# A fused two-layer LoRA kernel: loads dealt to two queues, a reordered front part and a split product with ppT stationary

## The chip, the cores and the metric

The kernel runs on one core of one Trainium2 chip. A time is the device time of one execution in microseconds (us). Lower is better. All data are float32 in memory.

## The reference, cut to what matters

There are 1024 tokens (32 batch entries of 32) with 512 features, and two layers. Each adds to x an "ffn" of a "cond" of x.

```python
# layer 0
Bx   = x @ B_sel.T ; c = Bx @ A_sel.T                # rank 16, adapter chosen by itok_B_3_7 for each batch entry
p    = softmax(c @ W_router.T); combine = top-2 of p, renormalised      # 8 experts
x    = x + c @ W_base.T + b_base + 2 * sum_e combine_e * (c @ A_e.T) @ B_e.T
# layer 1
lg   = x @ Wr.T + 5 * one_hot(itok_B_0_7)            # 8 experts
g    = softmax over the top 2 of lg
c    = x @ W.T + 2 * sum_e g_e * (x @ A_e.T) @ B_e.T
q    = c @ f1Wr.T                                    # 4 experts, gates: softmax over the top 2 of q
x    = x + 4 * sum_e gate_e * (c @ f1A_e.T) @ f1B_e.T
```

## The kernel before, in words

The tokens are 8 tiles of 128; a half is 4 tiles. Activations are held transposed (features on partitions), so products chain without further transposes. Matrices are merged ahead of the tokens: H = (c0B x) with a mask that keeps the rows of the chosen adapter, M1 = c0A times f0W (so that layer 0's base part is M1 H), and Q = c1W times ppT (so that layer 1's router and A products come straight from x). ppT is the transposed block of f1A and f1Wr, 68 columns (NPP).

Products that need full precision are split: each operand is stored as a high part, rounded to float32r, and a low part, the remainder (`pair`). `split_products` (L776) then issues hi x hi, lo x hi and hi x lo into one PSUM bank: L783, L787 and L791. ScalarE makes the high parts and VectorE the low parts (`low`, L495), which is why nearly all of VectorE's subtractions stand on L498. All transposes go through `transposes` (L768, L773).

Five engines have an order written by hand and meet through semaphores:
- SyncE (SP) issues all loads except those of x0 and x1, which ScalarE issues (L278 to L297, L337, L338), and the stores at the end (L299 to L303). `ld[...]` is the semaphore of each load.
- TensorE's order is L928 to L1023. c0B and tiles x0 to x3 are transposed (`x_tile`, L798), the ids are spread over the partitions by a small product (`spread_ids`, L821), then H of the first half is multiplied (`h0`, L806), f0W is transposed in four chunks (L940), f0A, small (f1A, f1Wr and both routers) and rows (bias and c1Wr) are transposed (L943 to L950), M1 is formed (L954), the narrow product for the router of layer 0 (L961), and so on with x4 to x7, log0, Q (L973), c1BP (L979) and H of the second half (L985). x1T (L855) is the first product that adds to the tokens; log1_part (L865), mid (L878), y_back (L887) and y (L902) or y_stacked (L915) follow for groups of tiles.
- The six PSUM banks for transposes are filled in the order of FILLS (L62): `fill` (L752) waits until the occupant before in that bank has been copied out. SPLITS (L70) is the order in which the high and low parts are counted.
- ScalarE's order is L396 to L475, VectorE's L687 to L748, GpSimd's L309 to L333 (constants, and copies that put the expert axis behind the feature block: `repack`, L325).

VectorE works out mask0 and lang_hit from the ids (L696 to L712) directly ahead of H of the first half (`H_half(0)`, L715), which multiplies the product by the mask (L524). ScalarE casts H in its own `H_half` (L371).

At the end the tokens' transposed sum is turned back by transposes into a PSUM bank and the last product is added there. For tiles 0 to 3 the operand mixedT holds two tiles, one in each half of the partitions, and `y` issues two matmuls of 64 rows for each step, one a tile. Tiles 4 to 7 use stackedT: high part in rows 0 to 63, low part in rows 64 to 127, so that two matmuls of 128 rows are enough (`y_stacked`).

## Time and profile before

| | us |
|---|---|
| median of three runs | 69.61 |
| lowest and highest | 69.27, 70.03 |
| the profiled execution, its own time | 70.26 |
| its span, first to last instruction | 68.5 |
| busy: TensorE, its weight loads | 63.3, 56.3 |
| busy: VectorE, ScalarE, GpSimd | 41.8, 29.9, 4.3 |

The profile is that of one execution. PE is TensorE's matmuls, PEld its weight loads, DVE is VectorE, ACT ScalarE, POOL GpSimd, SP SyncE; a q behind a name is the queue that issues DMAs. L773 is line 773 of the kernel. Times are counted from the first instruction. An operand's name ends in w, c or t for the banks `wide`, `cbank` and `tbank`. A matmul of two float32 operands appears as two instructions.

### The profile page before, as it was taken

How to read it: one execution, taken by the hardware profiler on the slowest of the kernel's cores; microseconds unless marked ns; L12 is line 12 of the kernel's file. 1: busy time of each engine (PE TensorE's matmuls, PEld its weight loads, DVE VectorE, ACT ScalarE, POOL GpSimd, SP SyncE). 2: the span in 40 equal slices, each digit the busy share in tenths (PEclk: the TensorE clock that was granted, in tenths of full speed). 3: DMA queues.
4: the chain of work that ended last, by engine and by line, in shares of the span. 5: the costliest groups of instructions: out<-in, count | busy, mean ns of one | idle time of the engine just before them, and what ended most of it. 6: DMA issues, size and time to landing. Idle time of an engine off the chain costs nothing.

```text
span 68.5 us, 1175 instructions
## 1 busy us (share of the span) xinstructions
PE 63.3 (92%) x406; PEld 56.3 (82%) x406; DVE 41.8 (61%) x176; ACT 29.9 (44%) x65; POOL 4.3 (6%) x17
## 2 busy tenths in 40 slices
PE   3996999899999999999999999999999999999900
PEld 3985999698999998798789999878998896867800
DVE  4205974991469950474779924899588849586120
ACT  0706994990589518678001006103010223759620
POOL 4500000300004600000000000000000000000000
PEclk9999999999999999999999999999999999999999
DMA  0998999999993000000000000000000000164982
GB/s 0 291 365 234 346 333 272 282 415 412 290 259 59 0 0 0 0 0 10 5 0 0 0 0 5 0 0 0 0 0 0 0 10 0 77 230 159 339 327 99
DMA packets 7330, 8.25 MB, mean 120 GB/s; under 512 B 4036, under 2 KB 4296, under 8 KB 7196
## 3 DMA queue, kind: packets, MB, share of 16 engines
q1 hardware_dynamic: 6892, 7.52, 35.0%
q10 hardware_dynamic: 432, 0.66, 2.7%
q8 instruction: 3, 0.05, 0.3%
q14 instruction: 3, 0.02, 0.1%
HBM read 6.07 MB, written 2.10 MB: 119 GB/s over the span
## 4 chain that ended last, share of the span: by engine, by line
PE 76%; DMA 13%; SPq 4%; issue 1%; ACT 1%
PE c L873 16%; DMA f0A_sb<-in_L_ffn_A_dram 13%; PE t L773 8%; PE w L783 5%; PE w L787 5%; PE w L791 5%; PE w L975 5%; PE c L899 3%; PE c L836 3%; PE c L883 3%; PE c L791 3%; PE c L787 3%; PE c L783 3%; PE c L773 3%; PE w L899 3%; PE c L961 1%
## 5 line engine op out<-in xcount | busy, mean ns | idle before, releaser
L873 PE MATMUL c<-Q,xT 128*128 128x204 f32 x64 | 11.9, 337 | 0.0
L873 PEld LDWEIGHTS c<-Q,xT 128*128 128x128 f32 x64 | 10.9, 190 | 0.1
L346 ACT ACTIVATE expd<-shifted 128x32 f32<-128x32 f32 (+2 forms) x8 | 1.8, 222 | 11.6 <-DVE shifted L626 8.7
L646 DVE SCALAR_TENSOR_TENSOR gated<-picked,inv,c 128x128 f32<-128x128 f32 x16 | 4.6, 344 | 0.1
L819 PE MATMUL w<-gatedT 128*128 128x128 f32 x12 | 2.9, 434 | 1.1 <-DVE gatedT L687 1.1
L659 DVE SCALAR_TENSOR_TENSOR xT<-c,bcol,xT 128x512 f32<-128x512 f32 x4 | 2.9, 748 | 1.5 <-PE c L791 1.5
L378 ACT CAST gatedT_hi<-t 128x512 fp32r<-128x512 f32 x2 | 1.2, 586 | 5.9 <-PE t L773 5.9
L975 PE MATMUL w<-ppT,c1W_sb 128*128 128x68 f32 x32 | 3.7, 273 | 0.0
L390 ACT COPY gatedT<-t 128x256 f32<-128x256 f32 (+1 forms) x3 | 1.3, 444 | 5.4 <-PE t L773 5.4
L659 DVE SCALAR_TENSOR_TENSOR xT<-w,bcol,xT 128x512 f32<-128x512 f32 x4 | 3.0, 749 | 1.1 <-PE w L791 1.1
L975 PEld LDWEIGHTS w<-ppT,c1W_sb 128*128 128x128 f32 x32 | 3.7, 192 | 0.0
L819 PEld LDWEIGHTS w<-gatedT 128*128 128x128 f32 x12 | 2.6, 330 | 1.1 <-DVE gatedT L687 1.1
L498 DVE TENSOR_TENSOR xTs_lo<-t,xTs_hi 128x512 fp32r<-128x512 f32 x4 | 2.6, 681 | 0.7 <-ACT xTs_hi L359 0.7
L498 DVE TENSOR_TENSOR gatedT_lo<-t,gatedT_hi 128x512 fp32r<-128x512 f32 x2 | 1.4, 692 | 2.5 <-ACT gatedT_hi L378 2.5
L394 ACT COPY x_sb<-w 128x512 f32<-128x512 f32 x4 | 2.4, 588 | 1.1 <-PE w L925 0.5
L498 DVE TENSOR_TENSOR f0WT_lo<-c,f0WT_hi 128x512 fp32r<-128x512 f32 x4 | 2.6, 684 | 0.4 <-ACT f0WT_hi L369 0.4
L498 DVE TENSOR_TENSOR xTs_lo<-c,xTs_hi 128x512 fp32r<-128x512 f32 x4 | 2.6, 683 | 0.1
L498 DVE TENSOR_TENSOR c0BT_lo<-t,c0BT_hi 128x512 fp32r<-128x512 f32 x1 | 0.7, 690 | 3.2 <-ACT c0BT_hi L397 3.2
L773 PE MATMUL c<-ident,x_sb 128*128 128x128 f32 x16 | 2.1, 276 | 0.5 <-DMA x_sb<-in_x_dram 0.5
L773 PE MATMUL t<-ident,gated 128*128 128x128 f32 x16 | 2.6, 276 | 0.0
L365 ACT COPY xT<-c 128x512 f32<-128x512 f32 x4 | 2.3, 612 | 0.7 <-DVE xTs_lo L498 0.7
L365 ACT COPY xT<-t 128x512 f32<-128x512 f32 x4 | 2.5, 616 | 0.3 <-DVE xTs_lo L498 0.3
(177 smaller groups left out, 152.8 us busy)
## 6 DMA issues: line engine op xcount, KB each, us to landing
out_dram<-x_sb SPq DMA_DIRECT2D x7, 256.0 KB, 2.5
f0W_sb<-in_L_ffn_W_base_dram SPq DMA_DIRECT2D x1, 1024.0 KB, 7.6
x_sb<-in_x_dram SPq DMA_DIRECT2D x1, 1024.0 KB, 8.3
c1W_sb<-in_L_cond_W_dram SPq DMA_DIRECT2D x1, 1024.0 KB, 11.3
x_sb<-in_x_dram ACTq DMA_DIRECT2D x2, 256.0 KB, 4.1
x_sb<-in_x_dram SPq DMA_DIRECT2D x2, 256.0 KB, 4.5
c0B_sb<-in_L_cond_B_dram SPq DMA_DIRECT2D x1, 256.0 KB, 3.1
c0A_sb<-in_L_cond_A_dram SPq DMA_DIRECT2D x1, 256.0 KB, 8.6
```

The costliest lines, as they stand in the source:

```text
L365: nc.scalar.copy(xT[:, :, i * P:(i + 1) * P], cols(t, P)).then_inc(xT_ready, 1)
L498: return nc.vector.tensor_tensor(lo, full, hi.bitcast(F32), ALU.subtract).then_inc(lo_ready, 1)
L646: last = nc.vector.scalar_tensor_tensor(out=gated[:, tiles[k], :].rearrange("p (e r) -> p e r", r=R), in0=pk[:, k, :].unsqueeze(2).to_broa ...
L659: nc.vector.scalar_tensor_tensor(out=xT[:, j, s], in0=x1T_bank(h, j)[:, :], scalar=bcol[:, j:j + 1], in1=xT[:, j, s], op0=ALU.add, op1=ALU ...
L773: last = nc.tensor.transpose(dst[0:m, c * k:(c + 1) * k], s, ident[0:k, 0:k])
L783: nc.tensor.matmul(dst, a[c][0], b[c][0], start=start and c == 0, stop=False, skip_group_check=True)
L787: nc.tensor.matmul(dst, a[c][1], b[c][0], start=False, stop=False, skip_group_check=True)
L791: last = nc.tensor.matmul(dst, a[c][0], b[c][1], start=False, stop=stop and c == n - 1, skip_group_check=True)
L819: nc.tensor.matmul(wide[1][:, 0:P], gatedT1[:, 0:P], gatedT1[:, 0:P], start=True, stop=True)
L873: last = nc.tensor.matmul(cbank[i // TPB][:, o:o + NQ], xT[:, c, i * P:(i + 1) * P], Q[:, c, :], start=(c == 0 and i % TPB == 0), stop=(c ...
L899: nc.tensor.matmul(b[:, at:at + P], xT[:, c, i * P:(i + 1) * P], ident[:, :], is_transpose=True, start=(at == 0), stop=False, skip_group_c ...
L975: last = nc.tensor.matmul(wide[1][:, c * NPP:(c + 1) * NPP], c1W_sb[:, j, c * P:(c + 1) * P], ppT[:, j, :], start=(j == 0), stop=(j == C - ...
```

## The change

- Loads: x3, half of f0W and x5 move to ScalarE's queue; x4 gets its own load in front of f0W, x6 and x7 share one. The ids are loaded to all 128 partitions (two loads behind c0A) and no longer go through TensorE; batch_row is gone.
- TensorE: x4 is transposed ahead of f0W, x5 between f0W and M1, M1 ahead of f0A, small and rows; x6 and x7 follow, then the narrow product, h0 of the second half, f0B, c1A and log0 of both halves.
- c0A's high part is made by GpSimd instead of ScalarE.
- Q: ppT becomes the stationary operand. c1W and ppT are split, 12 matmuls of 512 columns give WP (68 x 512), ScalarE copies it, and four transposes put it where Q's part was. c1W's high part is four casts on ScalarE, its low part two subtractions on VectorE and two on GpSimd.
- VectorE and ScalarE: their orders follow; VectorE's mask steps stand between the subtractions, and H of the first half comes behind x5. ScalarE casts H ahead of M1, and copies f0A, small and rows behind M1.
- End: `y`, `mixed_T` and `mixedT` are gone; tiles 0 to 3 use stackedT too.
- The warm-up products read a constant that the program sets up by itself.

```diff
-FILLS = [["c0B", "x3", "small", "x5", "a0", "b0", "b1", "b2", "m6"],
- ["x0", "f0A", "x4", "f1B", "a1", "m0", "m1", "m7"],
- ["x1", "fW0", "rows"], ["x2", "fW1"], ["fW2", "x6", "c1A"], ["fW3", "x7", "f0B"]]
+FILLS = [["c0B", "fW1", "small", "f0B", "a0", "b0", "b1", "b2", "m6"],
+ ["x0", "fW2", "rows", "c1A", "f1B", "a1", "m0", "m1", "m7"],
+ ["x1", "fW3", "x6"], ["x2", "x4"], ["x3", "x5"], ["fW0", "f0A", "x7"]]
...
-SPLITS = ["c0B", "x0", "x1", "x2", "x3", "fW0", "c0A", "fW1", "fW2", "fW3", "H0", "M1", "x4", "x5", "x6", "x7", "f0B", "a0", "H1", "f1B", "a1", "m0",
-  "m1", "m6", "m7"]
+SPLITS = ["c0B", "x0", "x1", "x2", "x3", "x4", "fW0", "fW1", "fW2", "fW3", "x5", "H0", "M1", "x6", "x7", "f0B", "a0", "H1", "f1B", "a1",
+  "m0", "m1", "m6", "m7"]
...
 sp.dma_start(c0B_sb[:, :], er_rows(c0B)).then_inc(ld["c0B"], 16)
 sp.dma_start(x_sb[:, 2, :], x_tok[:, 2, :]).then_inc(ld["x2"], 16)
-sp.dma_start(x_sb[:, 3, :], x_tok[:, 3, :]).then_inc(ld["x3"], 16)
-sp.dma_start(ids_i[:, 0:NB], ids0.rearrange("(a b) -> a b", a=1).to_broadcast([BPT, NB])).then_inc(ld["ids"], 16)
-sp.dma_start(ids_i[:, NB:NB + TILES], ids1.rearrange("(i q) -> q i", q=BPT),
-             allow_slow_non_contiguous=True).then_inc(ld["ids"], 16)
-sp.dma_start(f0W_sb[:, :, :], f0W.rearrange("(k p) d -> p k d", p=P)).then_inc(ld["f0W"], 16)
+sp.dma_start(x_sb[:, 4, :], x_tok[:, 4, :]).then_inc(ld["x4"], 16)
+sp.dma_start(f0W_sb[:, 0:TPB, :], f0W_k[:, 0:TPB, :]).then_inc(ld["f0W"], 16)
 sp.dma_start(c0A_sb[:, :, :, :].rearrange("p e j r -> p e (j r)"), four_rows(c0A)).then_inc(ld["c0A"], 16)
+sp.dma_start(ids_i[:, 0, :], ids0.rearrange("(a b) -> a b", a=1).to_broadcast([P, NB])).then_inc(ld["ids"], 16)
+sp.dma_start(ids_i[:, 1, :], ids1.rearrange("(a b) -> a b", a=1).to_broadcast([P, NB])).then_inc(ld["ids"], 16)
 sp.dma_start(f0A_sb[:, :], er_rows(f0A)).then_inc(ld["f0A"], 16)
 sp.dma_start(rows_sb[0:ER4, :], er_rows(f1A)).then_inc(ld["rows"], 16)
 sp.dma_start(rows_sb[ER4:NPP, :], f1Wr).then_inc(ld["rows"], 16)
 sp.dma_start(rows_sb[F0WR_AT:F0WR_AT + E, :], f0Wr).then_inc(ld["rows"], 16)
 sp.dma_start(rows_sb[C1WR_AT:C1WR_AT + E, :], c1Wr).then_inc(ld["rows"], 16)
 sp.dma_start(rows_sb[B_AT:NR, 0:P], f0b.rearrange("(c p) -> c p", p=P)).then_inc(ld["rows"], 16)
-sp.dma_start(x_sb[:, HALF:TILES, :], x_tok[:, HALF:TILES, :]).then_inc(ld["xh1"], 16)
+sp.dma_start(x_sb[:, 6:8, :], x_tok[:, 6:8, :]).then_inc(ld["x67"], 16)
...
+pool.wait_ge(ld["c0A"], 16)
+nc.gpsimd.tensor_copy(c0A_split[0][:, :, :, :], c0A_sb[:, :, :, :].rearrange("p e j r -> p j e r")).then_inc(c0A_hi_made, 1)
 repack("c0A", c0A_sb, c0A_er[:, :, :, :])
 repack("f0B", f0B_sb, f0B_er[:, :, :, :])
+for j in (2, 3):
+    pool.wait_ge(c1W_hi_made, j + 1)
+    nc.gpsimd.tensor_tensor(c1Ws[1][:, j, :], c1W_sb[:, j, :], c1Ws[0][:, j, :].bitcast(F32),
+                            ALU.subtract).then_inc(c1W_lo_pool, 1)
 repack("c1B", c1B_sb, c1B_er[:, :, :, :])
...
 act.dma_start(x_sb[:, 0, :], x_tok[:, 0, :]).then_inc(ld["x0"], 16)
 act.dma_start(x_sb[:, 1, :], x_tok[:, 1, :]).then_inc(ld["x1"], 16)
+act.dma_start(x_sb[:, 3, :], x_tok[:, 3, :]).then_inc(ld["x3"], 16)
+act.dma_start(f0W_sb[:, TPB:C, :], f0W_k[:, TPB:C, :]).then_inc(ld["f0W"], 16)
+act.dma_start(x_sb[:, 5, :], x_tok[:, 5, :]).then_inc(ld["x5"], 16)
...
     x_full(i)
-f0W_chunk(0)
-act.wait_ge(ld["c0A"], 16)
-nc.scalar.copy(c0A_split[0][:, :, :, :], c0A_sb[:, :, :, :].rearrange("p e j r -> p j e r")).then_inc(hi_ready, 1)
-for j in range(1, C):
+x_tile(4)
+for j in range(C):
     f0W_chunk(j)
+x_tile(5)
 H_half(0)
+act.wait_ge(m1_wide_done, 1)
+nc.scalar.copy(M1[0][:, :], wide[1][:, :]).then_inc(hi_ready, 1)
 t = take("f0A")
 free("f0A", nc.scalar.copy(f0T_narrow[:, :, 0:ER], cols(t, ER)))
 t = cols(take("small"), NO4)
 nc.scalar.copy(f0T_narrow[:, :, ER:N0], t[:, :, F0WR_AT:F0WR_AT + E])
+nc.scalar.copy(ppTs[0][:, :, :], t[:, :, 0:NPP]).then_inc(ppT_hi_made, 1)
 free("small", nc.scalar.copy(ppT[:, :, :], t[:, :, 0:NPP]))
 t = cols(take("rows"), NR)
 nc.scalar.copy(bcol[:, :], t[:, 0, B_AT:NR])
 free("rows", nc.scalar.copy(Q[:, :, ER:ER + E], t[:, :, C1WR_AT:C1WR_AT + E]))
-act.wait_ge(m1_wide_done, 1)
-nc.scalar.copy(M1[0][:, :], wide[1][:, :]).then_inc(hi_ready, 1)
-act.wait_ge(m1_narrow_done, 1)
-nc.scalar.copy(M1_narrow[:, :], cbank[3][:, 0:N0]).then_inc(narrow_ready, 1)
-x_tile(4)
-x_tile(5)
-x_full(4)
 x_tile(6)
 x_tile(7)
-exps(E, HALVES[0])
-x_full(5)
-x_full(6)
-x_full(7)
+act.wait_ge(m1_narrow_done, 1)
+nc.scalar.copy(M1_narrow[:, :], tbank[0][:, 0:N0]).then_inc(narrow_ready, 1)
+for i in range(HALF, TILES):
+    x_full(i)
+act.wait_ge(ld["c1W"], 16)
+act.wait_ge(m1_wide_done, 1)
+for j in range(C):
+    nc.scalar.copy(c1Ws[0][:, j, :], c1W_sb[:, j, :]).then_inc(c1W_hi_made, 1)
...
-act.wait_ge(qp_done, 1)
-nc.scalar.copy(Q[:, :, ER + E:NQ], cols(wide[1], NPP))
-nc.scalar.activation(c1BP[:, :], wide[1][:, bp_at:bp_at + NPP], ACT.Copy, scale=L1_SCALE).then_inc(qp_ready, 1)
 t = take("c1A")
 free("c1A", nc.scalar.copy(Q[:, :, 0:ER], cols(t, ER)))
+exps(E, HALVES[0])
+act.wait_ge(wp_done, 1)
+nc.scalar.copy(WP_sb[:, :], wide[1][0:NPP, :]).then_inc(wp_copied, 1)
+act.wait_ge(qp_done, 1)
+nc.scalar.activation(c1BP[:, :], wide[0][:, 0:NPP], ACT.Copy, scale=L1_SCALE)
+nc.scalar.copy(Q[:, :, ER + E:NQ], cols(wide[1], NPP)).then_inc(qp_ready, 1)
 gated_T("a0", HALVES[0])
 H_half(1)
...
-mixed_T("m0", GROUPS[0])
+stacked_T("m0", GROUPS[0])
...
 for i in range(HALF):
     x_tile(i)
-dve.wait_ge(ids_spread, 1)
-nc.vector.tensor_scalar(mask0[:, :], wide[1][:, ids_at:ids_at + NB], -float(R), part_f[:, 0:1], ALU.mult,
+x_tile(4)
+f0W_low(0)
+dve.wait_ge(c0A_hi_made, 1)
+nc.vector.tensor_tensor(c0A_split[1][:, :, :, :], c0A_sb[:, :, :, :].rearrange("p e j r -> p j e r"),
+                        c0A_split[0][:, :, :, :].bitcast(F32), ALU.subtract).then_inc(c0A_lo_made, 1)
+f0W_low(1)
+dve.wait_ge(ld["ids"], 32)
+nc.vector.tensor_copy(ids_f[:, :, :], ids_i[:, :, :]).then_inc(setup_step, 1)
+f0W_low(2)
+dve.wait_ge(setup_step, 3)
+nc.vector.tensor_scalar(mask0[:, :], ids_f[:, 0, :], -float(R), part_f[:, 0:1], ALU.mult,
                         ALU.add).then_inc(setup_step, 1)
-nc.vector.tensor_tensor(lang_hit[:, :, :],
-                        wide[1][:, ids_at + NB:ids_at + NB + TILES].unsqueeze(2).to_broadcast([P, TILES, E]),
-                        expert_f[:, :].unsqueeze(1).to_broadcast([P, TILES, E]),
-                        ALU.is_equal).then_inc(setup_step, 1)
+f0W_low(3)
 dve.wait_ge(setup_step, 4)
 nc.vector.tensor_single_scalar(below[:, :], mask0[:, :], float(R) - 0.5, op=ALU.is_lt).then_inc(setup_step, 1)
-dve.wait_ge(setup_step, 6)
+x_tile(5)
+dve.wait_ge(setup_step, 5)
 nc.vector.scalar_tensor_tensor(out=mask0[:, :], in0=mask0[:, :], scalar=-0.5, in1=below[:, :], op0=ALU.is_gt,
                                op1=ALU.mult).then_inc(setup_step, 1)
-
-dve.wait_ge(setup_step, 7)
+dve.wait_ge(setup_step, 6)
 H_half(0)
-f0W_low(0)
-low("c0A", c0A_split[1][:, :, :, :], c0A_sb[:, :, :, :].rearrange("p e j r -> p j e r"), c0A_split[0][:, :, :, :])
-for j in range(1, C):
-    f0W_low(j)
 H_low(0)
 low("M1", M1[1][:, :], wide[1][:, :], M1[0][:, :])
-x_tile(4)
-x_tile(5)
+x_tile(6)
+x_tile(7)
+for q in range(BPT):
+    s = slice(q * S, (q + 1) * S)
+    nc.vector.tensor_tensor(lang_hit[s, :, :], ids_f[s, 1, q:NB:BPT].unsqueeze(2).to_broadcast([S, TILES, E]),
+                            expert_f[s, :].unsqueeze(1).to_broadcast([S, TILES, E]), ALU.is_equal)
+dve.wait_ge(ppT_hi_made, 1)
+dve.wait_ge(emptied[fill_bank("small")], copied_count("small"))
+nc.vector.tensor_tensor(ppTs[1][:, :, :], ppT[:, :, :], ppTs[0][:, :, :].bitcast(F32),
+                        ALU.subtract).then_inc(ppT_lo_made, 1)
+H_half(1)
+dve.wait_ge(m1_wide_done, 1)
+for j in (0, 1):
+    dve.wait_ge(c1W_hi_made, j + 1)
+    nc.vector.tensor_tensor(c1Ws[1][:, j, :], c1W_sb[:, j, :], c1Ws[0][:, j, :].bitcast(F32),
+                            ALU.subtract).then_inc(c1W_lo_dve, 1)
 dve.wait_ge(consts_made, 4)
-interleave(gate0(0), x_tiles(6, 7))
+interleave(gate0(0))
 low("f0B", f0BT[1][:, :], BT_full[:, :], f0BT[0][:, :])
-H_half(1)
 gated_low("a0", HALVES[0])
 H_low(1)
 interleave(x1T_half(0), gate0(1))
...
-mixed_low("m0", GROUPS[0])
+stacked_low("m0", GROUPS[0])
...
+    if a_lo == "c0A":
+        pe.wait_ge(c0A_lo_made, 1)
+    elif a_lo:
         pe.wait_ge(lo_ready, split_count(a_lo))
...
-    if h == 1:
-        for n in ("c1A", "f0B"):
-            pe.wait_ge(emptied[fill_bank(n)], copied_count(n))
+    pe.wait_ge(xT_ready, full_count(6 + h))
...
-                       None, [f"a{h}"], [f"a{h}"]).then_inc(x1T_done, 1)
+                       "f0B", [f"a{h}"], [f"a{h}"]).then_inc(x1T_done, 1)
...
-pe.wait_ge(warm_made, 1)
 warm(6)
...
     x_tile(i)
-spread_ids()
 h0(0, range(0, TPB))
 h0(0, range(TPB, HALF))
-pe.wait_ge(ld["f0W"], 16)
+pe.wait_ge(ld["x4"], 16)
+x_tile(4)
+pe.wait_ge(ld["f0W"], 32)
 for j in range(C):
     f0W_T(j)
+pe.wait_ge(ld["x5"], 16)
+x_tile(5)
+chunks = [f"fW{j}" for j in range(C)]
+pe.wait_ge(c0A_hi_made, 1)
+last = split_products(wide[1][:, :], [(er(c0A_split[0], j), er(c0A_split[1], j)) for j in range(C)],
+                      [part(f0WT, slice(None), j) for j in range(C)], True, True, "c0A", chunks, chunks)
+last.then_inc(m1_wide_done, 1)
 pe.wait_ge(ld["f0A"], 16)
 done("f0A", transposes(fill("f0A"), C, lambda j: o4(f0A_sb[:, :])[:, j, :]))
 pe.wait_ge(ld["rows"], 80)
...
-
-chunks = [f"fW{j}" for j in range(C)]
-pe.wait_ge(hi_ready, split_count("c0A"))
-last = split_products(wide[1][:, :], [(er(c0A_split[0], j), er(c0A_split[1], j)) for j in range(C)],
-                      [part(f0WT, slice(None), j) for j in range(C)], True, True, "c0A", chunks, chunks)
-last.then_inc(m1_wide_done, 1)
+pe.wait_ge(ld["x67"], 16)
+x_tile(6)
+x_tile(7)
+
 pe.wait_ge(repacked, 1)
-for n in ("f0A", "small"):
+for n in ("f0A", "small", "rows"):
     pe.wait_ge(emptied[fill_bank(n)], copied_count(n))
 for j in range(C):
-    last = nc.tensor.matmul(cbank[3][:, 0:N0], er(c0A_er, j), f0T_narrow[:, j, :], start=(j == 0), stop=(j == C - 1))
+    last = nc.tensor.matmul(tbank[0][:, 0:N0], er(c0A_er, j), f0T_narrow[:, j, :], start=(j == 0), stop=(j == C - 1))
 last.then_inc(m1_narrow_done, 1)
-pe.wait_ge(ld["xh1"], 16)
-x_tile(4)
-x_tile(5)
+pe.wait_ge(H_ready, 1)
+h0(1, HALVES[1])
 pe.wait_ge(narrow_ready, 1)
-log0(0)
-x_tile(6)
-x_tile(7)
-
-pe.wait_ge(ld["c1W"], 16)
-pe.wait_ge(lo_ready, split_count("M1"))
-for c in range(C):
-    for j in range(C):
-        last = nc.tensor.matmul(wide[1][:, c * NPP:(c + 1) * NPP], c1W_sb[:, j, c * P:(c + 1) * P], ppT[:, j, :],
-                                start=(j == 0), stop=(j == C - 1), skip_group_check=True)
-pe.wait_ge(repacked, 3)
-for j in range(C):
-    last = nc.tensor.matmul(wide[1][:, bp_at:bp_at + NPP], er(c1B_er, j), ppT[:, j, :], start=(j == 0),
-                            stop=(j == C - 1), skip_group_check=True)
-last.then_inc(qp_done, 1)
+pe.wait_ge(repacked, 2)
 done("f0B", transposes(fill("f0B"), C, lambda j: er(f0B_er, j)))
 pe.wait_ge(ld["c1A"], 16)
 done("c1A", transposes(fill("c1A"), C, lambda c: c1A_sb[:, c * P:(c + 1) * P]))
-h0(1, HALVES[1])
+log0(0)
+log0(1)
+
+pe.wait_ge(lo_ready, split_count("M1"))
+pe.wait_ge(c1W_hi_made, C)
+pe.wait_ge(ppT_hi_made, 1)
+for j in range(C):
+    nc.tensor.matmul(wide[1][0:NPP, :], ppTs[0][:, j, :], c1Ws[0][:, j, :], start=(j == 0), stop=False,
+                     skip_group_check=True)
+pe.wait_ge(ppT_lo_made, 1)
+for j in range(C):
+    nc.tensor.matmul(wide[1][0:NPP, :], ppTs[1][:, j, :], c1Ws[0][:, j, :], start=False, stop=False,
+                     skip_group_check=True)
+pe.wait_ge(c1W_lo_dve, 2)
+for j in range(C):
+    if j == 2:
+        pe.wait_ge(c1W_lo_pool, 2)
+    last = nc.tensor.matmul(wide[1][0:NPP, :], ppTs[0][:, j, :], c1Ws[1][:, j, :], start=False, stop=(j == C - 1),
+                            skip_group_check=True)
+last.then_inc(wp_done, 1)
+pe.wait_ge(repacked, 3)
+for j in range(C):
+    nc.tensor.matmul(wide[0][:, 0:NPP], er(c1B_er, j), ppT[:, j, :], start=(j == 0), stop=(j == C - 1),
+                     skip_group_check=True)
+pe.wait_ge(wp_copied, 1)
+transposes(wide[1], C, lambda c: WP_sb[:, c * P:(c + 1) * P]).then_inc(qp_done, 1)
 gated_T("a0", 1, HALVES[0])
 pe.wait_ge(repacked, 5)
 done("f1B", transposes(fill("f1B"), C, lambda j: f1B_er[:, j, :, :, :].rearrange("p h e r -> p (h e r)")))
-log0(1)
-x1T(0, [0, 1, 2])
+x1T(0, [0, 1])
 pe.wait_ge(qp_ready, 1)
-x1T(0, [3])
+x1T(0, [2, 3])
...
-mixed_T("m0", 4, GROUPS[0])
+stacked_T("m0", 4, GROUPS[0])
...
-y_back([0, 1])
-y(0, 0)
+y_back([0])
+y_stacked("m0", 0)
+y_back([1])
+y_stacked("m0", 1)
 y_back([2])
 gated_T("b2", 6, GROUPS[2])
 y_back([3])
 mid(2)
 stacked_T("m1", 7, GROUPS[1])
-y(0, 2)
+y_stacked("m0", 2)
+y_stacked("m0", 3)
```

## Rows read from the trace of the kernel before

**Rows 1.** The page: TensorE's and the other engines' busy time.

```profile
PE 63.3 (92%) x406; PEld 56.3 (82%) x406; DVE 41.8 (61%) x176; ACT 29.9 (44%) x65; POOL 4.3 (6%) x17
```

**Rows 2.** The chain of work that ended last, in order of time: start, us, what.

```profile
12.95 1.38 PE t L773 x8
...
14.62 0.97 PE w L783 x4
...
17.42 0.93 PE c L961 x8
18.35 0.87 PE t L773 x8
19.22 0.93 PE c L836 x8
...
21.02 3.52 PE w L975 x32
...
26.32 0.94 PE w L783 x4
```

**Rows 3.** The timeline of TensorE alone, 0 to 35 us: start, us, what.

```profile
3.99 1.08 PE L773 MATMUL t<-ident,c0B_sb 128*128 128x128 f32 x4
...
6.15 1.09 PE L773 MATMUL c<-ident,x_sb 128*128 128x128 f32 x8 [0.53 <-DMA x_sb<-in_x_dram]
...
7.51 0.31 PE L825 MATMUL w<-ids_f,batch_row 128*128 128x40 f32 x2
7.66 0.72 PE L783 MATMUL w<-xTs_hi,c0BT_hi 128*128 128x256 f32 x4
...
10.57 2.12 PE L773 MATMUL c<-ident,f0W_sb 128*128 128x128 f32 x16
...
30.85 0.48 PE L783 MATMUL c<-H_hi,M_hi 128*128 128x512 f32 x1
```

**Rows 4.** The timeline of all engines, the rows of VectorE, ScalarE and GpSimd.

```profile
9.76 0.19 DVE L711 SCALAR_TENSOR_TENSOR mask<-mask,below 128x32 f32<-128x32 f32 x1
...
10.85 0.69 DVE L524 TENSOR_TENSOR H_full<-w,mask 128x512 f32<-128x512 f32 x1 [0.90 <-PE w L791]
11.30 0.59 ACT L369 CAST f0WT_hi<-c 128x512 fp32r<-128x512 f32 x1 [0.93 <-PE c L773]
11.91 0.69 DVE L498 TENSOR_TENSOR f0WT_lo<-c,f0WT_hi 128x512 fp32r<-128x512 f32 x1 [0.38 <-ACT f0WT_hi L369]
...
11.95 0.61 POOL L327 COPY c0A_er<-c0A_sb 128x512 f32<-128x512 f32 x1 [9.17 <-DMA c0A_sb<-in_L_cond_A_dram]
12.44 1.55 ACT L369 CAST f0WT_hi<-c 128x512 fp32r<-128x512 f32 x3
...
13.18 1.88 DVE L498 TENSOR_TENSOR f0WT_lo<-c,f0WT_hi 128x512 fp32r<-128x512 f32 x3
...
14.39 0.61 ACT L409 COPY f0T_narrow<-t 128x512 f32<-128x512 f32 x1
...
15.28 0.25 ACT L415 COPY Q<-c 128x32 f32<-128x32 f32 x1
...
29.16 0.69 DVE L524 TENSOR_TENSOR H_full<-w,mask 128x512 f32<-128x512 f32 x1 [0.76 <-PE w L791]
...
30.08 0.62 ACT L374 CAST H_hi<-H_full 128x512 fp32r<-128x512 f32 x1
```

**Rows 5.** The page's DMA issues: KB each, us from issue to landing.

```profile
f0W_sb<-in_L_ffn_W_base_dram SPq DMA_DIRECT2D x1, 1024.0 KB, 7.6
...
c0A_sb<-in_L_cond_A_dram SPq DMA_DIRECT2D x1, 256.0 KB, 8.6
```

**Rows 6.** The page's 40 slices of 1.71 us: granted clock, loads.

```profile
PEclk9999999999999999999999999999999999999999
...
GB/s 0 291 365 234 346 333 272 282 415 412 290 259 59 0 0 0 0 0 10 5 0 0 0 0 5 0 0 0 0 0 0 0 10 0 77 230 159 339 327 99
```

**Rows 7.** The chain again, the product for two tiles.

```profile
57.16 0.89 PE w L910 x6
```

More of the change, by code:

```diff
@@ L129, in adaln_ffn_two_layers @@
         ppT = sb("ppT", [P, C, NPP])
+        ppTs = pair("ppTs", [P, C, NPP])
+        WP_sb = sb("WP_sb", [NPP, D])
         Q = sb("Q", [P, C, NQ])
@@ L165, in adaln_ffn_two_layers @@
         tbank = [bank("t0"), bank("t1"), *cbank]
-        ld = {k: sem("ld_" + k) for k in ("c0B", "x0", "x1", "x2", "x3", "xh1", "c0A", "f0W", "f0A", "rows", "ids",
+        ld = {k: sem("ld_" + k) for k in ("c0B", "x0", "x1", "x2", "x3", "x4", "x5", "x67", "c0A", "f0W", "f0A", "rows", "ids",
                                           "f0B", "c1W", "c1A", "c1B", "f1B")}
@@ L207, in adaln_ffn_two_layers @@
         out_tok = out.rearrange("b s d -> (b s) d").rearrange("(i p) d -> p i d", p=P)
+        f0W_k = f0W.rearrange("(k p) d -> p k d", p=P)
         def er_rows(w):
```

76 lines of the change are left out of this document (20 added, 56 removed).

## The prediction

> **What bounds the kernel now.** I read the busy shares first [rows 1]. TensorE is busy for 92% of the span and no other engine for more than 61%. The chain of work that ended last says the same in order of time [rows 2]: from the arrival of f0A at 12.9 us on, it is one TensorE group behind the other up to the last tile's products. So from 12.9 us on a microsecond of TensorE's work is a microsecond of the kernel, and so is a microsecond in which it is made to wait. Ahead of that, TensorE's own timeline [rows 3] shows it waiting for the load of x1 (0.53 before 6.15) and for f0A (the f0W transposes are issued at 0.11 apart from 10.57, thus until 12.32, and f0A's start at 12.95: 0.63). The other engines matter only where a copy of theirs is late for TensorE; their speed is in [rows 4].
>
> **Front part: what TensorE gains.** I count the instants at which TensorE's groups end, as the chain does: another engine starts 0.04 after them (h0(1), three groups of 0.94 from 26.32, ends at 29.12; VectorE's H_full starts at 29.16 [rows 2, 4]). The first half's H product ends 0.04 ahead of its reader, which started at 10.85 [rows 4], so at 10.81. Taken away is the ids product, 0.15 (7.51 to 7.66 [rows 3]), so it ends at 10.66. Then come x4 (0.44, half of the 0.87 for two tiles [rows 2]) to 11.10, the f0W transposes (16 at 0.11, 1.75) to 12.85, x5 to 13.29, and M1, which takes 2.80 (14.62 to 17.42 [rows 2]), to 16.1. Before, M1 ended at 17.42: 1.3 are gained, but f0A, small and rows are still to do.
>
> Do the loads allow it? f0W (1 MB) took 7.6 us to land from its issue at 2.83, at 10.43, and c0A landed 8.6 after 3.28, at 11.9 [rows 5]. Now x4 (0.25 MB) stands in front of f0W and x5 beside c0A. At the 350 GB/s or so that the queues moved [rows 6], 0.25 MB cost 0.7. Against it, the ids transfers no longer lie in front of f0W, where the rate fell to 234 for a slice of 1.71 us [rows 6], a loss of some 0.5. So f0W lands between 10.2 and 11.1 and is due at 11.10; c0A between 11.9 and 12.6, and GpSimd's copy of it (0.61 [rows 4]) is due for VectorE at 12.97. I take no wait, and up to 0.5 for the upper end.
>
> On the trace the rate with SP's queue alone (from the fifth slice on, 6.9 us) was about that with two queues (third slice): 346 and 365 GB/s [rows 6]. The Trainium skill, "DMA: Bandwidth & Descriptors", Issuing engines are not separate DMA queues, says the same as a rule: both queues feed the same 16 DMA engines. By it the second queue brings bytes in no sooner, which speaks against a rival below.
>
> **Front part: what is late next.** VectorE's order is now x4, f0W chunk 0, c0A, chunk 1, ids, chunk 2, mask, chunk 3, mask, x5, mask, and only then H_full of the first half. ScalarE casts x4 at 11.14; VectorE follows 0.61 later (11.30 to 11.91 [rows 4]), at 11.76. Seven subtractions at 0.61 apart (three in 1.88, the last lasting 0.69 [rows 4]) are 4.27, four small steps of some 0.18 (one lasts 0.19 [rows 4]) are 0.72: H_full starts at 16.75. Before, it started at 10.85. ScalarE's order puts the cast of H ahead of the cast of M1. H's cast starts 0.92 after H_full (29.16 to 30.08 [rows 4]): 17.67, though M1 has been there since 16.1. M1's cast follows at 18.19 (0.52 apart, three in 1.55 [rows 4]), and the copy of f0A at 18.71, to 19.32.
>
> TensorE meanwhile does f0A and small (1.38 [rows 2]), rows (0.3), x6 (0.44), to 18.2 or earlier. x7's transposes go into the bank of f0A and wait for its copy: 19.35, a stall of 1.1. They end at 19.8. The narrow product waits for the bank of rows. Before, ScalarE went from f0A to the end of rows in 1.14 (14.39 to 15.53 [rows 4]); now one more copy of 272 columns lies between (0.27 apart): 18.71 + 1.41 = 20.12. A second stall of 0.35; the product (0.93 [rows 2]) ends at 21.1. ScalarE casts x6 and x7 at 20.1 and 20.62, to 21.2. So h0 of the second half starts at 21.25.
>
> **Middle part.** From 21.25 on TensorE does h0(1), 2.80, with 0.05 for the switch; f0B and c1A, 0.87; both log0, 1.86; the new product, 12 matmuls of 512 columns at 0.233 apart (four in 0.93 [rows 2]), 2.80; c1B, eight products as short as log0's, 0.9; four transposes of its result, 0.44; a0 and f1B, 0.87. The sum is 10.6, and x1T(0) starts at 31.85, counted as issued. Before it was issued at 30.85 [rows 3]: 1.0 later. The edit on ppT is by itself a gain: 3.52 [rows 2] become 2.80 + 0.44, so 0.28 less. Bounds for it are 0.6 less (transposes free) and 0.6 more (0.88, twice the step per transpose, and a wait of 0.4 for the copy of the product).
>
> Covers, in order. c1W's four casts on ScalarE, 2.1, come behind x_full of x7 and end near 25.8; the product starts at 26.8. VectorE's two c1W subtractions and ppT's are done by 26.1. GpSimd's two, which the trace does not show, lie between a copy (0.61 [rows 4]) and two of them (1.22): they start at 25.3 and end by 27.8 at most, due at 29.1; the repack of c1B behind them is due at 29.6. Without that cover every microsecond late is one of the kernel's. The copy of the product (0.6) lies beside c1B's 0.9. gate0(0) starts at 26.2 and ends near 30.1, due at 31. The four lang_hit steps and ids_f's wider cast fall where VectorE has room or are counted. The warm-up from a constant may start earlier, but x1's load is what TensorE waits for next: nothing, bounds 0 and 0.1.
>
> **End.** A pair of tiles cost 0.89 (six matmuls, two at a time [rows 7]); two single tiles have four matmuls of 512 columns one after the other, 0.93 by the step above. That is 0.04 more, twice; 0.1 counted for both. m0 needs four transposes instead of two, 0.11 each like those of rows 3: 0.22 more. Together 0.3. The wider cast and subtraction of m0 (64x512 instead of 128x256, some 0.25 more on either engine) lie where both wait for TensorE. Between 31.85 and the end the order is unchanged. The bounds are 0.1 and 0.5.
>
> **Sum.** 1.0 + 0.3 = 1.3 more. The profiled execution lasted 70.26 with a span of 68.5; it becomes 71.6 with 69.8. The median of the runs shown, 69.61, lies 0.65 below that execution, so I carry the difference over: **70.9 us**. The likeliest case's own range is 70.3 to 71.6: the stall at x7 moves one for one with the start of H_full, which I trust to 0.3, and the terms above add 0.4.
>
> **The rivals.**
> - *ScalarE does not hold TensorE* (not slower). Place: 16.1 to 21.2 us. If H_full were ready when M1 ends, M1's cast would start at 16.14, f0A's copy at 16.66, the banks would be free in time, and TensorE would go through: x7 to 18.7, narrow to 19.6, h0(1) at 19.6 instead of 21.25. 1.65 less: 69.3, within 1%. It decides from an H_full at 15.2 or earlier; each 0.1 later costs 0.1. For it: VectorE had idle time in this stretch before (0.38 at one place [rows 4]), and the front could run more tightly than I lay it. Against it: seven subtractions at a measured pace.
> - *The loads run faster on two queues* (slightly slower to faster). The gap of 0.53 before x1 goes, and c0B's transposes, 0.22 each (3.99 to 4.86) as against 0.11 later [rows 3], and x0's speed up in part: 0.6 to 1.4 less, 69.9 in the middle. The rates above speak against it.
> - *f0W or c0A lands late.* x4 in front of f0W and x5 against c0A's 1024 small pieces. One microsecond late at M1 is one at the end: 71.9. For it: c0A landed 1.5 after f0W though a quarter of its size [rows 5].
> - *TensorE falls to its slow pace in the stalls near 18 and 20 us*, as in the first transposes. h0(1) would cost up to twice, 2.8 more: 73.7. In the trace gaps of 0.5 to 0.6 had no such result [rows 3], and the granted clock reads 9 (90% or more) in every slice [rows 6]. The Trainium skill, "TensorE: Matmul & The Clock Gate", HAM oscillation — how this bites in real kernels, has the clock fall from 2.4 to 1.2 GHz when TensorE idles for long; a gap as long as this one stands nowhere in this trace.
>
> **How the numbers follow.** Forecast 0.54, ScalarE does not hold 0.18, faster loads 0.10, late loads 0.13, slow pace 0.05. A measurement of this kernel tells about 1% (0.7 us) from no change. The forecast is slower by over 1% in 0.46 of its 0.54 and within 1% in the rest; late loads and slow pace are slower. The first rival is split between faster (0.07) and within 1% (0.11), the second 0.06, 0.03 and 0.01. That gives faster 0.13, within 1% 0.22, slower 0.65. The range leaves out the slow pace and the far side of the first rival: 69.5 to 72.3.
>
> **What would show it.** H_full of the first half should start near 16.8 and ScalarE's cast of H near 17.7, with M1's cast behind it and M1's product ended near 16.1. TensorE should show an idle time before x7 released by ScalarE's copy of f0A, and a shorter one before the narrow product. The new product should cost 2.8, with no wait for GpSimd, and the first x1T product be issued near 31.9. The tail from there to the end should be 0.3 longer. The prediction is wrong in its main step if TensorE runs through 17 to 21 us without a gap; in its second if it waits for f0W or c0A before 13.3.

## The result, and the profile after

The kernel after takes 71.23 us (median of five runs, 70.82 to 72.22) against 69.78 (five runs, 69.27 to 70.03): 1.020 times the time before, 95% interval 1.014 to 1.027. The forecast was 70.9 in a range of 69.5 to 72.3. Here and below a median is over all executions, while a ratio leaves out slow ones (over 1.5% above the fastest of the same kernel), so the two need not match to the last digit.

The page of the profiled execution after (own time 70.94, span 69.1), busy time and the loads in 40 slices of 1.73 us, answers to [rows 1, 6]:

```profile
PE 62.4 (90%) x386; PEld 54.5 (79%) x386; DVE 45.8 (66%) x180; ACT 32.1 (46%) x70; POOL 7.4 (11%) x18
PEclk9999999999999999999999999999999999999999
GB/s 0 289 352 345 380 370 186 177 360 398 305 257 120 4 0 0 0 5 0 0 9 0 0 0 0 5 0 0 0 0 0 0 0 9 98 173 193 293 292 170
```

TensorE works 0.9 less than before and still finishes later: its last product ends at 66.25 instead of 65.17. So it waits more. The loads drop to 186 and 177 GB/s for two slices, in which the ids are fetched. TensorE's own timeline [rows 2, 3 before] shows where it waits; the bracket is the idle time ahead of a row and what released it:

```profile
4.05 0.63 PE L779 MATMUL t<-ident,c0B_sb 128*128 128x128 f32 x4 [0.37 <-DMA c0B_sb<-in_L_cond_B_dram]
...
5.78 1.09 PE L779 MATMUL c<-ident,x_sb 128*128 128x128 f32 x8 [0.66 <-DMA x_sb<-in_x_dram]
7.54 0.66 PE L779 MATMUL c<-ident,x_sb 128*128 128x128 f32 x4 [0.67 <-DMA x_sb<-in_x_dram]
...
10.91 0.60 PE L779 MATMUL c<-ident,x_sb 128*128 128x128 f32 x4
...
16.61 0.63 PE L779 MATMUL c<-ident,f0A_sb 128*128 128x128 f32 x4
...
19.39 0.66 PE L779 MATMUL c<-ident,x_sb 128*128 128x128 f32 x4 [0.97 <-ACT f0T_narrow L408]
20.30 1.17 PE L948 MATMUL t<-f0T_narrow,c0A_er 128*128 128x136 f32 x8 [0.25 <-ACT Q L415]
21.28 1.17 PE L789 MATMUL w<-xTs_hi,c0BT_hi 128*128 128x512 f32 x4
...
31.92 0.48 PE L789 MATMUL c<-H_hi,M_hi 128*128 128x512 f32 x1
```

The 0.97 ahead of x7 and the 0.25 ahead of the narrow product are the two forecast stalls; the 0.67 ahead of x3 is not in the forecast. The other engines' timeline says who was late [rows 4 before]:

```profile
17.02 0.69 DVE L524 TENSOR_TENSOR H_full<-w,mask 128x512 f32<-128x512 f32 x1
...
17.75 0.62 ACT L376 CAST H_hi<-H_full 128x512 fp32r<-128x512 f32 x1 [3.17 <-DVE H_full L524]
...
24.96 2.37 DVE L729 TENSOR_TENSOR f0WT_lo<-c1W_sb,f0WT_hi 128x512 fp32r<-128x512 f32 x2
25.36 3.12 POOL L328 TENSOR_TENSOR f0WT_lo<-c1W_sb,f0WT_hi 128x512 fp32r<-128x512 f32 x2 [3.68 <-ACT f0WT_hi L425]
...
27.93 0.60 DVE L626 TENSOR_TENSOR shifted<-listed,best 128x32 f32<-128x32 f32 x1
...
29.89 1.12 DVE L646 SCALAR_TENSOR_TENSOR gated<-picked,inv,c 128x128 f32<-128x128 f32 x4
```

ScalarE idles for 3.17 behind x5's cast because H's cast is next in its order and H_full comes only at 17.02. M1's product, ended at 16.8, waits behind it. At 25 us VectorE's and GpSimd's subtractions run side by side: of VectorE's two the first takes 0.68 and the second 1.77.

### The profile page after: what moved, and what is told of

It reads as the page before. It is cut to its first block, busy times and chain, and to the rows that moved or that the text cites. A ratio compares the mean times of both kernels' runs of the same rounds, so it can differ in the third digit from the quotient of the medians.

```text
span 69.1 us, 1155 instructions
## 1 busy us (share of the span) xinstructions
PE 62.4 (90%) x386; PEld 54.5 (79%) x386; DVE 45.8 (66%) x180; ACT 32.1 (46%) x70; POOL 7.4 (11%) x18
## 4 chain that ended last, share of the span: by engine, by line
PE 64%; DVE 15%; DMA 8%; ACT 5%; issue 2%; ACTq 1%; DVEq 0%
PE c L868 16%; DMA x_sb<-in_x_dram 8%; PE t L779 7%; PE w L789 5%; PE w L795 5%; PE w L799 5%; DVE f0WT_lo L498 3%; PE c L878 3%; PE c L799 3%; PE c L795 3%; PE c L789 3%; PE w L894 3%; PE c L894 3%; DVE f0WT_lo L729 2%; PE t L948 2%
## 5 line engine op out<-in xcount | busy, mean ns | idle before, releaser
L498 DVE TENSOR_TENSOR xTs_lo<-c,xTs_hi 128x512 fp32r<-128x512 f32 x7 | 4.6, 687 | 4.5 <-ACT xTs_hi L361 4.5
L779 PE MATMUL c<-ident,x_sb 128*128 128x128 f32 x28 | 4.2, 279 | 2.3 <-DMA x_sb<-in_x_dram 1.3
L779 PEld LDWEIGHTS c<-ident,x_sb 128*128 128x128 f32 x28 | 3.1, 141 | 3.0 <-DMA x_sb<-in_x_dram 1.8
L361 ACT CAST xTs_hi<-c 128x512 fp32r<-128x512 f32 x7 | 4.0, 615 | 2.1 <-PE c L779 2.1
L367 ACT COPY xT<-c 128x512 f32<-128x512 f32 x7 | 3.6, 615 | 0.0
L829 PE MATMUL w<-const-float32-1.0 128*128 128x128 f32 x12 | 2.9, 432 | 0.8 <-PEq L1037 0.8
L328 POOL TENSOR_TENSOR f0WT_lo<-c1W_sb,f0WT_hi 128x512 fp32r<-128x512 f32 x2 | 3.1, 1575 | 3.7 <-ACT f0WT_hi L425 3.7
L829 PEld LDWEIGHTS w<-const-float32-1.0 128*128 128x128 f32 x12 | 2.6, 330 | 0.7 <-issue 0.7
L376 ACT CAST H_hi<-H_full 128x512 fp32r<-128x512 f32 x2 | 1.2, 620 | 3.2 <-DVE H_full L524 3.2
```

Of the source, the lines that this page charges most:

```text
L361: nc.scalar.copy(xTs[0][:, :, i * P:(i + 1) * P], cols(t, P)).then_inc(hi_ready, 1)
L367: nc.scalar.copy(xT[:, :, i * P:(i + 1) * P], cols(t, P)).then_inc(xT_ready, 1)
L498: return nc.vector.tensor_tensor(lo, full, hi.bitcast(F32), ALU.subtract).then_inc(lo_ready, 1)
L779: last = nc.tensor.transpose(dst[0:m, c * k:(c + 1) * k], s, ident[0:k, 0:k])
L829: nc.tensor.matmul(wide[1][:, 0:P], ones, ones, start=True, stop=True)
```

## The experiments

Runs 1 to 4, 5 to 8 and 9 to 12 were each made in the same rounds as runs of the kernel before, whose medians were 69.79, 69.78 and 69.46. Ratios are to those. "f0A to h0(1)" is from the issue of f0A's transposes to that of the second half's H product: 4.67 in the kernel after.

**1. M1's cast first.**

```diff
 # ScalarE
-H_half(0)
 act.wait_ge(m1_wide_done, 1)
 nc.scalar.copy(M1[0][:, :], wide[1][:, :])
 ...
 nc.scalar.copy(M1_narrow[:, :], tbank[0][:, 0:N0]).then_inc(narrow_ready, 1)
+H_half(0)
```

> The changed kernel with one order changed on ScalarE: it casts M1 and copies f0A, small and rows as they come, and casts H of the first half only behind M1_narrow (VectorE's H_low moves behind x7 to match). Theory (ScalarE, held by the cast of H, holds TensorE): the waits of TensorE before x7 (0.97 us) and before the narrow product (0.25) go, h0 of the second half is issued near 20.0 instead of 21.28, and the last product ends 1.0 to 1.3 earlier than 66.25; the time is that of the kernel before within 0.5%. Rival (the middle part is set by c1W's casts and subtractions and the first gate, whatever comes ahead): the waits go, but a wait of about the same size appears ahead of the c1W product or of a0, and the end moves by 0.3 at most.

Measured: 70.4 us (70.32 to 71.54), ratio 1.010 (1.003 to 1.018). TensorE's timeline of this run:

```profile
17.73 0.63 PE L779 MATMUL c<-ident,f0A_sb 128*128 128x128 f32 x4
...
19.98 1.17 PE L948 MATMUL t<-f0T_narrow,c0A_er 128*128 128x136 f32 x8
20.95 1.17 PE L789 MATMUL w<-xTs_hi,c0BT_hi 128*128 128x512 f32 x4
```

Both stalls are gone: f0A to h0(1) takes 3.22, 1.45 less. In this execution f0A was 1.12 later than in after's (slower first transposes, and VectorE waited 0.47 for the ids), which took most of it back: the last product ended at 65.61, 0.64 earlier where 1.0 to 1.3 had been expected, and the median is 1% above the kernel before's, not within 0.5%.

**2. x3 and x4 change queues.**

```diff
-sp.dma_start(x_sb[:, 4, :], ...)     -act.dma_start(x_sb[:, 3, :], ...)
+sp.dma_start(x_sb[:, 3, :], ...)     +act.dma_start(x_sb[:, 4, :], ...)
```

> The changed kernel with the loads of x3 and x4 exchanged between the two queues: x3 is again third on SP's queue, x4 third on ScalarE's. Theory A (a load on ScalarE's queue gets through later than one at the same place of SP's): x3's wait of 0.67 us shrinks to 0.2 or less and all that follows, H_full of the first half too, starts 0.3 to 0.6 earlier, the end as well. Theory B (bytes in flight set it, on whichever queue): x3's wait stays at 0.5 to 0.7 and nothing moves.

Measured: 72.23 us (71.27 to 72.84), ratio 1.032 (1.020 to 1.045). No wait ahead of x3, but H's product starts at 8.22 and not earlier than after's 7.95, as the first transposes ran at 0.22 apart. GpSimd's cast of c0A and the ids came later (VectorE waited 0.66 for the ids at 16.57), and M1 waited for VectorE (0.39 and 0.24). The profiled execution is the slowest of the four. So x3's wait went, as theory A has it, and nothing was gained, as theory B has it.

**3. Q as before the change** (32 products of 68 columns, no split of c1W).

```diff
-for j in range(C):
-    nc.tensor.matmul(wide[1][0:NPP, :], ppTs[0][:, j, :], c1Ws[0][:, j, :], ...)   # and two more rounds
+for c in range(C):
+    for j in range(C):
+        nc.tensor.matmul(wide[1][:, c * NPP:(c + 1) * NPP], c1W_sb[:, j, c * P:(c + 1) * P], ppT[:, j, :], ...)
```

> The changed kernel with the product for Q put back as it was: 32 short products with c1W stationary, no split of c1W and ppT, no copy and no transposes of the result. Theory (the new product is about as long as the old, 2.87 and 0.57 against 3.5, and costs only by the work of the other engines): log0 to a0 takes the same to 0.1 us, the wait of 0.26 before a0 goes, and the end moves 0.1 to 0.4 earlier. Rival (the new product is worth what was forecast, 0.28): the end comes 0 to 0.3 later.

Measured: 71.41 us (70.73 to 71.97), ratio 1.022 (1.011 to 1.032). From log0 to a0 (the transposes of the first gate's result) it takes 6.27 instead of 6.05 (25.02 to 31.07), and a0 does not wait. On this stretch the new product is worth 0.2 with its wait at a0 and 0.5 without. But ScalarE's extra copy of ppT is gone too, and with it the wait ahead of the narrow product: f0A to h0(1) takes 4.37 instead of 4.67. The first x1T product is issued at 31.73 instead of 31.92 and the last product ends at 66.02 instead of 66.25, though H's first product ended 0.04 later. So in the kernel after, the edit on Q as a whole costs 0.2 in place of the 0.28 it was to gain, and the theory (0.1 to 0.4 earlier) holds for the end. In the medians that is below what they tell.

**4. All of c1W's low part on VectorE.**

```diff
-for j in (2, 3): nc.gpsimd.tensor_tensor(c1Ws[1][:, j, :], ...)
-for j in (0, 1): nc.vector.tensor_tensor(c1Ws[1][:, j, :], ...)
+for j in range(C): nc.vector.tensor_tensor(c1Ws[1][:, j, :], ...)
```

> The changed kernel with all four c1W subtractions on VectorE, none on GpSimd. Theory (VectorE and GpSimd slow each other when both read SBUF: a subtraction took 1.1 to 1.3 us on VectorE and 1.56 on GpSimd, and a 32-column step 0.60 instead of 0.19): each subtraction on VectorE takes 0.6 to 0.7, four of them 2.4 to 2.7 in all, the small steps behind them 0.2, gate0(0) ends 0.3 to 0.6 earlier than 31.0, and the wait before a0 goes. Rival (the steps are slow by their own operands): four subtractions take 4.5 or more and the end moves 1 to 2 us later.

Measured: 72.22 us (72.0 to 72.56), ratio 1.037 (1.030 to 1.045). VectorE's timeline of this run:

```profile
26.59 2.48 DVE L724 TENSOR_TENSOR f0WT_lo<-c1W_sb,f0WT_hi 128x512 fp32r<-128x512 f32 x4
...
29.68 0.19 DVE L621 TENSOR_TENSOR shifted<-listed,best 128x32 f32<-128x32 f32 x1
```

Four subtractions cost what two did beside GpSimd's, the small step takes 0.19 instead of 0.60, and the wait at a0 is gone: h0(1) to x1T takes 10.32 instead of 10.64. That local gain of 0.3 is shown. It does not reach the end: from the first x1T product to the end of the last one it takes 34.64 instead of 34.33, as VectorE stands still for 0.48 between two steps of its last gate and TensorE's last transposes wait 0.26 for it. In runs 10 to 12, which have this edit too, VectorE stands for 0.24 and the stretch takes 34.47 to 34.50; in run 8 it takes 34.68; in the changed kernels without the edit 34.29 to 34.35. Why VectorE stands there is open. The front is worse besides: in this execution, the slowest of the four, VectorE waited 1.08 for the ids and M1 waited for VectorE (0.42 and 0.24). The edit changes nothing at that point, but that all four executions took 72.0 or more is not explained by that alone; the total of this run stays open.

**5. The kernel before with its end as changed** (tiles 0 to 3 through stackedT, four transposes for m0).

```diff
-y_back([0, 1])
-y(0, 0)
+y_back([0])
+y_stacked("m0", 0)
+y_back([1])
+y_stacked("m0", 1)
```

> The kernel before with only the end changed: tiles 0 to 3 through stackedT, one tile at a time, four transposes for m0, no pairs. Theory (read off the changed kernel's trace: from the first x1T product to the last product it took 34.09 us, before 34.07): TensorE's stretch from 31.1 to 65.2 keeps its length to 0.1 us and the time stays within 0.5%, because a pair costs 0.15 more in the group behind it (58.05, four transposes in 0.59 instead of 0.44), which the forecast left out. Rival (the forecast's sum): 0.3 longer.

Measured: 69.44 us (69.2 to 69.86, ten runs), ratio 0.997 (0.993 to 1.001). The chain of the kernel before, at its pairs (the first is in [rows 7]):

```profile
58.05 0.59 PE c L899 x4
...
60.20 0.89 PE c L910 x6
61.09 0.59 PE c L899 x4
```

And the chain of this run, L924 and L925 being one tile's products and L899 the transposes:

```profile
56.44 0.23 PE w L924
56.67 0.23 PE w L925
56.90 0.44 PE w L899 x4
```

The four transposes behind a pair take 0.59, behind a single tile 0.44. A pair therefore costs 0.89 + 0.15 = 1.04 and two single tiles 4 x 0.23 = 0.93: 0.1 less, twice, against the 0.2 of m0's two more transposes. The end costs nothing, not 0.3.

**6. The ids' loads early** (directly behind x2, in the kernel after).

```diff
 sp.dma_start(x_sb[:, 2, :], x_tok[:, 2, :])
+sp.dma_start(ids_i[:, 0, :], ids0....to_broadcast([P, NB]))
+sp.dma_start(ids_i[:, 1, :], ids1....to_broadcast([P, NB]))
```

> The changed kernel with the two ids loads issued right behind x2 on SP's queue instead of behind c0A; all orders of the engines as they are. Theory (the ids land late behind c0A's small pieces and hold VectorE in some executions, 0.5 to 1.1 us in three of five profiles): no wait of VectorE for ids, H_full of the first half starts 4.9 to 5.1 us behind VectorE's step on x4, and the median is 0.3 to 0.8 lower than the changed kernel's. Rival (256 small packets cost wherever they stand): x2, x4 and f0W land later by what the ids take, TensorE waits 0.3 to 1.0 more ahead of 11 us, and nothing is gained.

Measured: 73.86 us (72.52 to 75.13), ratio 1.049 (1.037 to 1.060). The page's loads:

```profile
GB/s 3 268 330 142 201 408 366 294 245 432 343 281 141 9 0 0 0 0 5 0 9 0 0 0 0 5 0 0 0 0 0 0 0 9 54 178 203 304 275 177
```

The dip moves with the loads: 142 and 201 GB/s at 5.3 to 8.8 us. They are 256 packets of 128 bytes, 32 KB in all. There TensorE cannot spare the bytes: it waits 0.50 for x3 and 1.07 for f0W.

**7. Mask and H_full early, on top of 6** (VectorE's mask steps and `H_half(0)` ahead of x4's subtraction).

```diff
+H_half(0)          # and its mask steps
 x_tile(4)
 f0W_low(0)
 ...
 x_tile(5)
-H_half(0)
```

> As the last, and VectorE also works out the mask and H_full of the first half ahead of its subtraction for x4. ScalarE's order is that of the changed kernel, H's cast ahead of M1's. Theory (H_full is late only by its place in VectorE's order): H_full starts near 11.2, ScalarE casts H in its idle time, M1's cast follows M1 at once, TensorE's waits before x7 and the narrow product go, and the last product ends 1.2 to 1.6 earlier than with only the loads moved. Rival: VectorE's later steps become late instead (the f0W subtractions by 0.7 to 1.3), M1 waits for them and 0.5 or less is gained.

Measured: 71.64 us (71.11 to 72.82), ratio 1.028 (1.018 to 1.037). Both stalls are gone (f0A at 19.99, h0(1) at 23.22: 3.23). The profiled execution, the slowest of the four, also shows something new, in TensorE's timeline and in the windows of its stretches (start:end, length, busy time of the engines, granted clock, DMA share, GB/s):

```profile
5.95 1.28 PE L778 MATMUL c<-ident,x_sb 128*128 128x128 f32 x8
9.51 0.83 PE L778 MATMUL c<-ident,x_sb 128*128 128x128 f32 x4 [2.27 <-DMA x_sb<-in_x_dram]
9.99 1.20 PE L788 MATMUL w<-xTs_hi,c0BT_hi 128*128 128x256 f32 x4
10.99 1.05 PE L794 MATMUL w<-xTs_hi,c0BT_lo 128*128 128x256 f32 x4
```

```profile
9.50:13.00 3.50, 3.49 (x18) 3.50 (x19) 1.41 (x5) 2.54 (x5) 0.00 (x0) 0.55 1.12 364
```

x3 came after 2.27 us of idleness, and then the granted clock was 0.55, about the lower of the two levels (1.2 GHz), until 13 us, with TensorE busy. A group of four products took 0.85 to 1.0 instead of 0.48. In the other three executions the granted clock over the whole span was 0.998 or more, so this is one execution's front.

**8. The same with all of c1W's low part on VectorE** (the edit of 4 on top of 7).

> As the last, and all c1W subtractions on VectorE. Theory (the contention costs the first gate 0.3 us and so a0's transposes their place): 0.2 to 0.4 less than the last one; the sum with it lies at or below the kernel before, ratio 0.985 to 1.0. Rival (VectorE's subtractions are then late for the c1W product, which comes earlier in this kernel): TensorE waits before the last third of that product and nothing is gained.

Measured: 72.22 us (71.27 to 73.07), ratio 1.029 (1.019 to 1.040). f0A to h0(1) 3.22, no wait at a0, h0(1) to x1T 10.34: both local gains again (the second is lost behind x1T, see 4). Its front was as bad as that of 7 (groups of 0.85 to 1.0 until 13 us, here with a granted clock of 1.00 in the row). With the ids early the total cannot show what the two edits bring. That asked for a front with the ids as before.

**9. The kernel after with the ids as before** (two small loads to 4 partitions ahead of f0W, TensorE's small product between x3 and H; mask's first step reads it there).

```diff
-sp.dma_start(ids_i[:, 0, :], ids0....to_broadcast([P, NB]))      # and ids1, behind c0A
+sp.dma_start(ids_i[:, 0:NB], ids0....to_broadcast([BPT, NB]))    # and ids1, ahead of f0W
...
+spread_ids()
 h0(0, range(0, TPB))
```

> The kernel after with the ids as before the change: two loads to 4 partitions ahead of f0W, spread by TensorE's small product; the order of everything else is kept. Theory (the 256 packets of 128 B of the broadcast loads cost load rate, and their late landing makes executions differ): the two slices around 10.3 to 13.7 us move 250 GB/s or more instead of 186 and 177, VectorE never waits for the ids, the small product takes 0.15 to 0.3 of TensorE, and the stall ahead of x7 (about 1.0) stays, as H still comes late. 70.8 to 71.1 us, with less spread. Rival (the broadcast costs nothing on the path): 71.4 to 71.5, the small product on top.

Measured: 71.26 us (71.12 to 71.67), ratio 1.026 (1.022 to 1.030). The load rate at 10 to 14 us is 299 and 303 GB/s instead of 186 and 177, and the runs lie within 0.55 instead of 1.4. The stalls stay (f0A to h0(1) takes 4.46). But it is not faster. The chain:

```profile
2.51 5.38 DMA ids_i<-in_itok_B_dram
...
8.24 0.39 PE w L847 x2
```

The small loads, fourth on SyncE's queue, landed at 7.9, and H's product waited for them (started at 8.45, after's at 7.95). So this run trades one wait for another, and what the broadcast costs the median is not settled by it: the spread shrank, as the theory has it, the median did not. In after's profiled execution nothing on TensorE's path was waiting for the broadcast; in those of runs 2 and 4 VectorE was (0.66 and 1.08), and M1 behind it.

**10. The same with M1's cast first and no GpSimd subtractions** (the edits of 1 and 4 on top of 9).

> The run before this one (ids as before), and M1's cast and f0A's, small's and rows' copies ahead of H's cast on ScalarE (with VectorE's order to match), and all of c1W's low part on VectorE. Theory: the stalls at x7, narrow and a0 go together (1.2 and 0.3 less): 69.4 to 69.7, thus level with the kernel before. Rival (the stalls hide a limit of the loads or of VectorE which then shows): 70.2 or more, with waits for DMA or VectorE between 13 and 21 us.

Measured: 70.15 us (69.79 to 70.7), ratio 1.011 (1.006 to 1.015): 1.11 less than 9, same chip and same rounds. f0A to h0(1) 3.23 (9: 4.46), no wait at a0 (9: 0.15). The waits went, but the time is not the 69.4 to 69.7 expected: H's first product ended 0.94 later than in 9, and the stretch behind x1T takes 34.50 (9: 34.29).

**11. The same with H_full early instead** (the VectorE edit of 7 and the edit of 4 on top of 9).

> Ids as before, VectorE's mask steps and H_full(0) ahead of x4's subtraction (H_full then starts near 11, as before the change), all of c1W's low part on VectorE. It removes the late H itself instead of reordering ScalarE. Theory (H_full's lateness is the cause of both stalls): no wait at x7 and narrow, 3.2 from f0A to h0(1), 69.4 to 69.8. Rival (seven subtractions behind H_full then come late for M1, one H_full and four small steps later than now): a wait for VectorE inside M1 of 0.5 to 1.4 and 70.2 or more.

Measured: 70.04 us (69.75 to 70.49, nine runs), ratio 1.008 (1.005 to 1.011): 1.22 less than 9. H_full starts at 12.16; M1 has no wait for VectorE, so the rival falls, but 69.4 to 69.8 is missed as well. TensorE's timeline:

```profile
17.46 0.63 PE L786 MATMUL c<-ident,f0A_sb 128*128 128x128 f32 x4
...
19.71 1.17 PE L964 MATMUL t<-f0T_narrow,c0A_er 128*128 128x136 f32 x8
20.69 1.17 PE L796 MATMUL w<-xTs_hi,c0BT_hi 128*128 128x512 f32 x4
```

**12. The same with x3 on SyncE's queue** (the edit of 2 on top of 11).

> The run before this one with x3 third on SyncE's queue and x4 third on ScalarE's, as in the swapped run of the kernel after. Theory (x3 is late by 0.67 because it is the third on ScalarE's queue, which also loads tables): 0.3 to 0.6 less than the run before. Rival (x3's place on the queue is only a matter of the total rate, the front is paced by bytes): x4 or f0W is late instead, or TensorE starts at its slow pace; no difference, 0.2 at most.

Measured: 70.01 us (69.75 to 71.04, ten runs), ratio 1.008 (1.005 to 1.011): no difference from 11. x3 is on time, and now H waits for the ids. The chain of this run:

```profile
2.54 5.55 DMA ids_i<-in_itok_B_dram
...
8.11 0.18 DVE ids_f L698
...
8.43 0.39 PE w L842 x2
```

No version beats the kernel before; run 5 is level with it. From the end of H's first product to the issue of x1T, run 12 needs 19.1 (11.6 to 30.73), run 5, with the front as before, 19.8 (10.65 to 30.48). So without its stalls the new order is 0.7 shorter. But the first H product ends 0.95 later, and so the edit on the loads costs more than the order gains.

## Why the prediction was right, and where it was off

**Main step: right.** H_full was forecast at 16.75 and started at 17.02; H's cast 17.67, measured 17.75; f0A's copy 18.71, measured 18.75; x7 19.35, measured 19.39, behind a wait of 0.97 (1.1); the wait at the narrow product 0.25 (0.35); h0(1) 21.25, measured 21.28. That the late H is the cause is shown from two sides: by ScalarE's order (runs 1, 10) and by VectorE's (7, 11) both stalls go, and the stretch shrinks from 4.67 (or 4.46) to 3.22. With a0's wait it is 1.1 to 1.2 us in the medians of 10 and 11 against 9. This is most of the loss of 1.45. One instant of this step missed without effect: M1's product ended at 16.8 and not 16.1, but ScalarE did not come to it before 18.27.

**Start of the front: two misses that partly cancelled.** The forecast took x3 as there. It came at 7.5 and cost 0.67. Against it, c0B's and x0's transposes ran at 0.11 apart in the profiled execution after, not 0.22 as before, and x1 was in place by 5.78 instead of 6.15. H's product ended at 11.07, counted as the forecast counts, for 10.66. VectorE's step on x4 was thus late (12.16 for 11.76), but its steps from there to H_full took 4.86 instead of 4.99, and H_full came only 0.27 late. Neither is a fixed term: in runs 1 and 2 the first transposes took 0.22 again and x3's wait was gone.

**Loads of f0W and c0A: right.** No wait for them in after's profile, as forecast. The margin is thin: in run 2 c0A landed at 13.6, and M1 started some 0.4 late behind GpSimd's cast of it.

**Loads on two queues: the rate rose somewhat, and it brought nothing.** From the start to 8.5 us the windows give 246 GB/s before, 262 in run 5, 271 after and 279 in run 12. From 3.8 to 8 us alone they give 300 before and 342 in run 5, 354 after and 396 to 399 in runs 9 to 12, whose ids loads are those of before. So two queues carried more there than the forecast had it, though their best slices in that stretch (403 and 406 in runs 9 and 12) are no better than the 415 that one queue reached later [rows 6]. The Trainium skill, "DMA: Bandwidth & Descriptors", Issuing engines are not separate DMA queues, has both queues feed the same engines; those slices agree with it. What the forecast did not draw from it: bytes for later come in beside those needed first. In all twelve executions with two queues H's first product ended later than before (row behind it at 10.91 to 14.39, before 10.57, run 5 10.65). c0B's transposes started at 3.99 before and 3.98 in run 5 without a wait, at 4.05 after, and at 4.19 to 4.62 in the eleven other executions with two queues, each time released by c0B's load. The ids show it most plainly. In run 12 SyncE issues the same loads as before up to them, at the same instants (the ids at 2.11 and 2.54, before 2.10 and 2.51), and only ScalarE's queue has three more. VectorE's first step on the ids, before and in run 12:

```profile
6.64 0.17 DVE L698 CAST ids_f<-ids_i 4x40 f32<-4x40 int32 x1 [0.23 <-DMA ids_i<-in_itok_B_dram]
...
8.11 0.17 DVE L698 CAST ids_f<-ids_i 4x40 f32<-4x40 int32 x1 [1.80 <-DMA ids_i<-in_itok_B_dram]
```

They land 1.47 later, and H's product waits for them. This comparison of rows leaves little else than the sharing as the cause of the 0.95 in run 12; no run gives the loads back to one queue with all else kept.

**Middle part: right in sum, one term mis-sized.** x1T was issued at 31.92 for 31.85. The forecast gave GpSimd's subtractions 0.61 to 1.22 each. They took 1.41 and 1.74, and VectorE's beside them 0.68 and 1.77 instead of 0.61 each: the two engines were taken as independent, a term put at nothing. gate0 ended at 31.02, not 30.1, so a0 waited 0.26. TensorE's WP product (c1W times ppT, the new Q product) was not held, and the slack hid all but that. Between log0 and a0 the new product gained 0.2 (0.5 without the wait), forecast 0.28. But the wait ahead of the narrow product, forecast at 0.35 in the front part and measured at 0.25, is the price of its extra copy, as run 3 shows. With it the edit on ppT is no gain but a loss of 0.2; the forecast had both terms in its sum and called the edit a gain.

**End: wrong, 0.3 where there was nothing.** The pair's price was read off its six products alone [rows 7]. The transposes behind it were 0.15 slower, as run 5 shows, and this cost went with the pairs. After, from the issue of x1T to the end of the last product it takes 34.33, before 34.32.

**The sum.** Forecast +1.3 on the profiled execution; TensorE's last product came 1.08 later, that is 1.3 less the 0.3 of the end, plus 0.1 in small terms. The median moved more, 1.45 (1.6 against the three runs that the forecast started from), and the profiled execution itself less, 70.26 to 70.94. In the profile of before the span ends 3.33 behind the last product, after 2.85: the last store took longer to land there. The offset that I carried over (0.65 from execution to median) was thus partly that store, and in 70.9 this error and the 0.3 of the end cancelled in part, which is luck. What moves the median beyond 1.08 is open; the runs show that the front varies (first transposes at 0.11 or 0.22 apart, VectorE waiting 0 to 1.08 for the ids), and not how often in the kernel after.

**The rivals.** "ScalarE does not hold TensorE" fell. "Faster loads": the rate rose, the gain of 0.6 to 1.4 did not come. "Slow pace in the stalls" did not happen behind the 0.97 (the groups after it ran at 0.23 per 512 columns, granted clock 1.00), yet run 7 shows a fallen clock behind a gap of 2.27. That the gap is its cause is not shown: in run 8 the same groups were as slow behind a gap of 0.81, at a clock recorded as 1.00. "f0W or c0A lands late" did not happen in after's profile; in run 6 f0W did, by 1.07.

## What to carry to other kernels

When an operation moves behind others on one engine, follow it to the engine that waits in order for it: H_full cost nothing itself, but its cast stood in front of M1's on ScalarE and held the copies behind it, and with them the two PSUM banks that TensorE needed. Follow an added copy the same way: the one for the new Q product cost 0.3 far ahead of that product. Read the price of an instruction from its group and from the group behind it (a pair's 0.89 was 1.04), and of a load from what the first product waits for, not from the rate. Where the front varies from execution to execution, judge an edit by the stretch that it touches, and by medians only in runs of the same round.

## What the hardware showed beyond the expected

- **VectorE and GpSimd hold each other up.** With both operands in SBUF, VectorE's 128x512 subtraction took 0.68 when issued ahead of GpSimd's and 1.77 when issued behind it (0.62 each in run 4, four in 2.48), and one of 128x32 0.60 instead of 0.19. GpSimd's two took 1.41 and 1.74; behind the end of VectorE's second (27.33) GpSimd's second ran 1.15 more, which is my estimate of its own time, as no run has it alone. The Trainium skill, "SBUF — State Buffer", Who interferes with whom, has a `tensor_tensor` with both inputs in SBUF contend with GpSimd's reads over a port pair that only one of them can hold at a time; by it the two engines' times would add up. The trace agrees within that estimate: two of 0.62 and two of that estimate make 3.54, and the four took 3.52 (24.96 to 28.48). The forecast had taken the two engines as independent.
- **A broadcast of 32 KB to 128 partitions** in 256 packets of 128 bytes halved the load rate for about 3.4 us wherever it stood (186 and 177 GB/s after, 142 and 201 in run 6), where the form with 4 partitions left it at 299 and 303.
- **TensorE's pace at the start varies.** The first transposes took 0.11 or 0.22 apart in executions of kernels with the same start, with a granted clock of 1.00 in the rows of either. In run 7, after 2.27 us without work, the granted clock was 0.55 from 9.5 to 13 us, with about twice the time for a group of products.
- **The products for two tiles at once** (two matmuls of 64 rows each) left the four transposes behind them 0.15 slower, both times before; in run 5 this is gone.
